# Four convolution layers in one kernel: transfers of the diagonal layer, its edge products and the last halves' statistics rearranged

**Profiler page.** One profiled execution on the slowest core, in us unless ns is written; L12 is line 12 of the kernel. 1 busy time (PEld: TensorE's weight loads), 2 busy tenths in 40 slices (PEclk: granted clock), 3 DMA queues, 4 the chain that ended last, 5 costly groups with the idle time before them and its releaser, 6 DMA issues.

```text
span 3268.6 us, 123552 instructions
## 1 busy us (share of the span) xinstructions
PE 2811.5 (86%) x51470; PEld 1305.7 (40%) x51470; DVE 1459.2 (45%) x2600; ACT 1149.6 (35%) x1099; POOL 687.2 (21%) x2122
## 2 busy tenths in 40 slices
PE   0999869998699987999869998799987999779997
PEld 0354423555235432345324453233632445324453
DVE  5544345444445434444344453444534445344431
ACT  0433333423334233333333333333333333433334
POOL 2222212212122121221212212122121221212211
PEclk9999989999899998999989999899998999989998
DMA  7767487764877648777587675866767766687645
GB/s 262 210 185 193 157 316 206 194 188 162 315 191 204 198 172 310 184 193 214 201 280 181 179 227 214 266 181 173 215 244 248 183 177 198 274 242 182 164 123 208
DMA packets 115312, 687.63 MB, mean 210 GB/s; under 512 B 30976, under 2 KB 31616, under 8 KB 34048
## 3 DMA queue, kind: packets, MB, share of 16 engines
q0 software_dynamic: 56320, 339.54, 34.8%
q1 hardware_dynamic: 58368, 339.46, 34.0%
HBM read 137.01 MB, written 134.49 MB: 83 GB/s over the span
## 4 chain that ended last, share of the span: by engine, by line
PE 80%; DMA 7%; issue 6%; DVE 4%; ACT 1%; POOL 1%; DVEq 0%; SPq 0%; another core or an unknown queue 0%; ACTq 0%; POOLq 0%
PE psum L832 67%; PE psum L861 11%; DMA out<-image 4%; DMA image<-x 2%; DVE early_agg L631 1%; ACT image L514 1%; DVE stats L627 1%; DVE stats L626 1%; ACT image L530 1%; PE psum L878 0%; PE psum L960 0%; PE psum L935 0%; POOL root L368 0%; DMA image<-image 0%; DVE square_w L697 0%
## 5 line engine op out<-in xcount | busy, mean ns | idle before, releaser
L832 PE MATMUL psum<-image,square_w 64*32 64x512 f32 x40960 | 2259.9, 599 | 96.0 <-issue 64.3
L832 PEld LDWEIGHTS psum<-image,square_w 64*32 64x32 f32 x40960 | 1073.3, 107 | 1245.7 <-issue 1213.0
L514 ACT ACTIVATE image<-psum,square_offset 128x1024 f32<-128x1024 f32 x768 | 857.4, 1116 | 1613.4 <-PE psum L832 1410.7
L626 DVE BATCH_NORM_STATS2 stats<-image 128x6 f32<-128x512 f32 x768 | 533.1, 694 | 1169.7 <-ACT image L514 1168.7
L861 PE MATMUL psum<-image,diagonal_w 64*32 64x512 f32 x8192 | 499.4, 631 | 101.4 <-issue 72.1
L627 DVE BATCH_NORM_STATS2 stats<-image 128x6 f32<-128x512 f32 x768 | 519.5, 676 | 0.0
L407 POOL DMA_DIRECT2D image<-image x360 | 178.5, 496 | 1576.6 <-PE psum L832 847.1
L609 DVE BATCH_NORM_STATS2 raw_stats<-image 128x6 f32<-128x512 f32 x512 | 315.4, 680 | 335.6 <-DMA image<-x 321.2
L530 ACT ACTIVATE image<-psum,offset 128x1024 f32<-128x1024 f32 x232 | 251.1, 1112 | 381.6 <-DMA out<-image 182.3
L861 PEld LDWEIGHTS psum<-image,diagonal_w 64*32 64x32 f32 x8192 | 174.4, 111 | 400.7 <-issue 399.8
L409 POOL DMA_DIRECT2D image<-image x360 | 177.3, 492 | 20.3 <-issue 18.1
(11 more groups left out here) (81 smaller groups left out, 454.7 us busy)
## 6 DMA issues: line engine op xcount, KB each, us to landing
image<-image SPq DMA_DIRECT2D x752, 259.0 KB, 5.2
image<-image POOLq DMA_DIRECT2D x744, 259.0 KB, 5.2
image<-x POOLq DMA_DIRECT2D x128, 1036.0 KB, 11.1
out<-image SPq DMA_DIRECT2D x128, 1024.0 KB, 12.0
image<-image SPq DMA_DIRECT2D x16, 194.2 KB, 5.5
image<-image POOLq DMA_DIRECT2D x16, 194.2 KB, 4.3
image<-image POOLq DMA_DIRECT2D x32, 64.8 KB, 4.5
image<-image SPq DMA_DIRECT2D x16, 64.8 KB, 6.3
```

What stands on the lines that cost most here:

```text
L514: nc.scalar.activation(image[:, u, 2 * m:2 * m + 2, at:at + W], psum[:, n % 4, :, :], ACT.Identity, bias=square_offset[:, :], scale=1.0).t ...
L626: nc.vector.bn_stats(stats[:, u, 2 * m, :], image[:, u, 2 * m, at:at + W])
L832: last = nc.tensor.matmul(psum[Q * cg:Q * cg + Q, n % 4, h, :], *p[t], start=(t == 0), stop=(t == taps(layer) - 1), tile_position=(SIDE * ...
```

**Starting point.**

| | before |
|---|---|
| median of 3 runs | 3271.92 us (3270.18 to 3273.8) |
| profiled execution, its own time | 3270.29 us |
| span of the profile | 3268.6 us |
| mean granted TensorE clock | 0.942 of full speed |
| TensorE matmuls busy | 2811.5 us (86%) |
| VectorE / ScalarE / GpSimd busy | 1459.2 / 1149.6 / 687.2 us |
| chain of work that ended last | PE 80%, DMA 7%, issue 6%, DVE 4%, ACT 1%, POOL 1% |
| stores of the output | 128, median 12.0 us from issue to landing |
| loads of images | 128, median 11.1 us |

**Task.**

```python
def _gn(v, G=8, eps=1e-5):          # mean and variance over each pair of channels
    ...
    return ((g - m) / jnp.sqrt(s + eps)).reshape(v.shape)

x = x + _L0_conv_ref(_gn(x), w_experts, bias, fc_w, fc_b)  # 3x3, reflect padding; the kernel is a
                                                           # softmax-weighted mix of 3 experts per image
x = x + _L1_conv_ref(_gn(x), L1_conv_weight)               # 3x3, circular (written with FFTs)
x = x + _L2_conv_ref(_gn(x), L2_conv_weight)               # 3x3, circular
x = x + _L3_conv_ref(_gn(x), L3_conv_filter_w)             # 5 taps along the diagonal, zero padding
```

**Modification.**

- Statistics: for the last two halves (30 and 31) of a square layer, VectorE reads one PSUM bank of the half directly while ScalarE evicts the other one, then they swap; the offset is added to the mean afterwards. The long aggregation now covers 14 units and runs before half 28; unit 14 is folded in after half 29, unit 15 at the end. The copies between the group moments and the variance are fewer.
- Diagonal layer: the six edge columns of each row are copied by VectorE into a tile of their own once GpSimd has levelled all units; `edge_columns` reads this copy and moves from half 7 to half 21; `flat_diagonal`, from which the offset comes, moves ahead of half 0.
- The loads of the next image wait for that copy instead of for the edge products. Unit 14 of the next image goes to slot 18, and its load follows that of unit 15. Slot 15 replaces 18 as a staging slot, and the slots are taken in the order 0, 1, 0, 2, 1, 0, 2, ...
- The lower rows of the first three shifted copies of the next image are issued by ScalarE before half 30, no longer by SyncE among the stores of turns 12 to 14.
- The first image is loaded by SyncE and ScalarE in turn, where GpSimd issued it.

Core of the diff:

```diff
 HALVES = 2 * UNITS
 SLOTS = 25
-RAW_SLOTS = (20, 21, 22, 23, 24, *range(6, UNITS), 19)
-FIRST_SLOTS = (5, 4, 3, *(16, 17, 18) * 4)
+RAW_SLOTS = (20, 21, 22, 23, 24, *range(6, UNITS - 1), 18, 19)
+FIRST_SLOTS = (5, 4, 3, *(16, 17, 15) * 4)
 PAD = 4
 WP = 518
 LEAN = 3
...
 CAPTURE_SLOTS = (21, 22, 19)
-STAGE_SLOTS = (16, 17, 18)
+STAGE_SLOTS = (16, 17, 15)
 STAGES = len(STAGE_SLOTS)
+TURN_STAGE = (0, 1, 0, 2, 1, 0, 2, 1, 0, 2, 1, 0, 2, 1, 0, 2)
 EARLY = (0, 1, 2, 3, 4)
 EARLY_AT = (1, 3, 5, 7, 9)
...
 DIAGONAL_COLS = 8 * Q
-EDGE_AFTER = 7
+EDGE_AFTER = 21
+EDGE_TAPS = 6
 EDGE_COLS = 4 * UNITS + len(SEAM_REPLACES)
 SCRATCH = 4096
 GROUP_EPS = 1e-5
 DMA = 16
-SMALL_STEPS = 36
-WHOLE, FIRST_PART, LAST_PART = 0, 1, 2
+SMALL_STEPS = 54
+WHOLE, LAST_PART = 0, 1
+DIRECT = HALVES - 2
 
 
 def build(nc, x, experts, w12, w3, eye_square, eye_diagonal, averages, small, inside, out, edges):
...
             return image[:, slot, :, :].rearrange("p k w -> p (k w)")
 
         def stage_rows(turn):
-            return slot_run(STAGE_SLOTS[turn % STAGES])[:, 0:K * W]
+            return slot_run(STAGE_SLOTS[TURN_STAGE[turn]])[:, 0:K * W]
+
+        def first_lower(img, u):
+            return img * (LAYERS * HALVES) - HALVES + (2 * ORDER.index(FIRST_SLOTS[u] - 1) + 2)
 
         def padded_level(img, layer, units):
             return img * UNITS + (UNITS if layer == 0 and units > len(EARLY) else units)
...
                 sp.dma_start(rows_of(shifted(layer, u), 0 + Q, Q),
                              rows_of(native(layer, u + 1), 0, Q)).then_inc(lower_in[ring_of(u)], DMA)
 
-            def first_rows(following, u):
-
-                level = sp.to_reg(following * (LAYERS * HALVES) - HALVES + (2 * ORDER.index(FIRST_SLOTS[u] - 1) + 2))
-                sp.wait_ge(filled, 1)
-                sp.wait_ge(conv_done, level)
-                next_rows(following, 0, u)
-
             def capture(img, layer):
 
                 level = sp.to_reg(img * UNITS + 1)
...
                              edge_all[:, :]).then_inc(edge_out, DMA)
 
             sp.wait_ge(filled, 1)
+            for u in (*EARLY, *ARRIVAL)[0::2]:
+                sp.dma_start(slot_run(native(0, u)), dram_unit(x, 0, u)).then_inc(first_in[u], DMA)
             sp.dma_start(group_avg[:, :, :], averages).then_inc(consts_in, DMA)
             sp.dma_start(tiny[:, :], small).then_inc(consts_in, DMA)
             sp.dma_start(expert_w[:, :, :], experts).then_inc(consts_in, DMA)
             sp.dma_start(w12_in[:, :], w12).then_inc(consts_in, DMA)
-            sp.dma_start(eye_sq[:, :], eye_square).then_inc(wide_in, DMA)
-            sp.dma_start(w3_in[:, :], w3).then_inc(wide_in, DMA)
-            sp.dma_start(inside_sb[:, :, :, :, :], inside).then_inc(wide_in, DMA)
-            sp.dma_start(eye_dg[:, :], eye_diagonal).then_inc(wide_in, DMA)
+            sp.wait_ge(padded[0], UNITS)
             for u in range(RING):
                 next_rows(0, 0, u)
 
                             capture(img, layer)
                     end_rows(img, layer)
                 for turn in range(UNITS):
-                    if 12 <= turn < 12 + RING:
-                        with sp.If(img < N_IMG - 1):
-                            first_rows(img + 1, turn - 12)
                     store(img, turn)
                     if turn == EDGE_AFTER // 2:
                         store_edges(img)
...
             nc.gpsimd.memset(minus_half[:, :], -0.5).then_inc(filled, 1)
             pool.wait_ge(filled, 1)
             for u in (*EARLY, *ARRIVAL):
-                pool.dma_start(slot_run(native(0, u)), dram_unit(x, 0, u)).then_inc(raw_in[u], DMA)
-            for u in EARLY:
-                reflect_raw(0, u)
+                pool.wait_ge(first_in[u], DMA)
+                reflect_unit(u)
             for u in range(RING):
                 next_rows(0, 0, u)
-            for u in ARRIVAL:
-                reflect_raw(0, u)
             pool.wait_ge(var_eps_done, 1)
             nc.gpsimd.tensor_tensor(root[:, :], var_eps[:, :], minus_half[:, :], ALU.pow).then_inc(root_done, 1)
 
                 pool.wait_ge(level_done, level)
                 for n, u in enumerate([UNITS - 1, 0, 1, *range(UNITS - 2, 1, -1)]):
                     level_unit(img, n, u)
-                    if n == 2:
+                    if n in (2, 3):
                         with pool.If(img < N_IMG - 1):
-                            load_after(img, ARRIVAL[0], LAST - 1, HALVES - 1)
+                            load_after(img, ARRIVAL[n - 2], LAST - 1, HALVES - 1)
                 with pool.If(img < N_IMG - 1):
                     level = pool.to_reg(img + 1)
                     pool.wait_ge(filled, 1)
-                    pool.wait_ge(edge_conv, level)
-                    for i, u in enumerate(ARRIVAL[1:]):
+                    pool.wait_ge(edge_kept, level)
+                    for i, u in enumerate(ARRIVAL[2:]):
                         load_after(img, u, LAST, 2 * ORDER.index(native(0, u) - 1) + 1)
-                        if i >= 2:
-                            reflect_raw(img + 1, ARRIVAL[i - 2])
+                        if i >= 1:
+                            reflect_raw(img + 1, ARRIVAL[i - 1])
                     for u in range(RING):
                         first_rows(img + 1, u)
                     for u in ARRIVAL[-3:]:
...
                 act.wait_ge(conv_done, level)
                 u, m = divmod(n, 2)
                 at = PAD - LEAN if layer == LAST - 1 else PAD
+                if n >= DIRECT:
+                    nc.scalar.activation(image[:, u, 2 * m, at:at + W], psum[:, n % 4, 0, :], ACT.Identity,
+                                         bias=square_offset[:, :], scale=1.0).then_inc(first_evicted, 1)
+                    level = act.to_reg(direct_level(img, layer, n))
+                    act.wait_ge(filled, 1)
+                    act.wait_ge(second_seen, level)
+                    nc.scalar.activation(image[:, u, 2 * m + 1, at:at + W], psum[:, n % 4, 1, :], ACT.Identity,
+                                         bias=square_offset[:, :], scale=1.0).then_inc(evicted, 1)
+                    return
                 nc.scalar.activation(image[:, u, 2 * m:2 * m + 2, at:at + W], psum[:, n % 4, :, :], ACT.Identity,
                                      bias=square_offset[:, :], scale=1.0).then_inc(evicted, 1)
...
                 nc.scalar.activation(stage_half(turn, 2 * m, 2), psum[:, n % TURNS, :, :].rearrange("p h w -> p (h w)"), ACT.Identity,
                                      bias=offset[:, 0:1], scale=1.0).then_inc(out_done, 1)
 
+            def first_rows(following, u):
+
+                level = act.to_reg(first_lower(following, u))
+                act.wait_ge(filled, 1)
+                act.wait_ge(conv_done, level)
+                level = act.to_reg(padded_level(following, 0, u + 2))
+                act.wait_ge(filled, 1)
+                act.wait_ge(padded[0], level)
+                act.dma_start(rows_of(shifted(0, u), 0, Q),
+                              rows_of(native(0, u), 0 + Q, Q)).then_inc(lower_in[ring_of(u)], DMA)
+                act.dma_start(rows_of(shifted(0, u), 0 + Q, Q),
+                              rows_of(native(0, u + 1), 0, Q)).then_inc(lower_in[ring_of(u)], DMA)
+
             def edge_halves(img):
 
                 level = act.to_reg(img + 1)
...
                                                 bias=offset[P - Q:P, i + 1:i + 2], scale=1.0)
                 last.then_inc(edge_done, 1)
 
+            act.wait_ge(filled, 1)
+            for u in (*EARLY, *ARRIVAL)[1::2]:
+                act.dma_start(slot_run(native(0, u)), dram_unit(x, 0, u)).then_inc(first_in[u], DMA)
+            act.dma_start(eye_sq[:, :], eye_square).then_inc(wide_in, DMA)
+            act.dma_start(w3_in[:, :], w3).then_inc(wide_in, DMA)
+            act.dma_start(inside_sb[:, :, :, :, :], inside).then_inc(wide_in, DMA)
+            act.dma_start(eye_dg[:, :], eye_diagonal).then_inc(wide_in, DMA)
             act.wait_ge(top_done, 1)
             nc.scalar.activation(expd[:, :], logits[:, :], ACT.Exp, bias=top[:, 1:2], scale=1.0,
                                  accum_out=total[:, 0:1]).then_inc(exp_done, 1)
...
                 act.wait_ge(offset_done, level)
                 for n in range(HALVES):
                     turn = n // 2
-                    if n % 2 == 0 and turn >= STAGES:
-                        level = act.to_reg(img * (out_uses(turn % STAGES) * DMA) + turn // STAGES * DMA)
+                    if n % 2 == 0:
+                        b = TURN_STAGE[turn]
+                        uses = TURN_STAGE[:turn].count(b)
+                        if uses > 0:
+                            level = act.to_reg(img * (out_uses(b) * DMA) + uses * DMA)
+                            act.wait_ge(filled, 1)
+                            act.wait_ge(x_out[b], level)
+                        else:
+                            with act.If(img > 0):
```

(135 more changed lines are left out.)

**Estimate beforehand.** TensorE was taken to bound the square layers, the DMA engines, once full, the diagonal layer. Savings of 36 us (boundaries), 25 us (diagonal layer) and 3 us (first loads) sum to 64 us, giving 3208 us, range 3178 to 3243 us.

**After the run.** Run time stayed within half a per cent, up by 0.19%.

The changed kernel took 3277.24 us (median of 14 runs, 3273.22 to 3280.57) against 3270.54 us before (14 runs): a ratio of 1.0019, 95% interval 1.0011 to 1.0028. The prediction was 3208 us.

A forecast was written before the change was run, and what follows sets the result against it.

The forecast's parts named there:

- ScalarE's issues at the end of the diagonal layer: Diagonal layer, right before ScalarE's last evictions: six transfers issued there cost some 3 us, at 0.58 us each.
- The start: Start of the kernel: loading the first image on two queues gives perhaps 3 us.
- Gain at the layer boundaries: Ends of square layers: 1.7 us saved at two boundaries per image, 1.1 us at the third; 4.5 us x 8 = 36 us.
- Gain in the diagonal layer: Diagonal layer: earlier loads and stores, less waiting and ScalarE's issues, save 3.5 us x 7 = 25 us net.
- The strongest way to a slower kernel: Image starts: shifted rows land too late, costing 77 us against 64 us gained, so 3285 us; chance of slower 0.06.

**Why the prediction was wrong.**

The prediction was 3208 us with 3178 to 3243 us as its range and a chance of 0.90 for faster; the measured time was 3277.2 us against 3270.5 us before. Most of its gains were real, but two costs of the same change took them all:

- **ScalarE's issues at the end of the diagonal layer: the step of the cost was mis-sized.** The change moved six transfers of the next image's shifted rows from SyncE to ScalarE, ahead of its last two evictions. The prediction charged them with some 3 us, at 0.58 us each (six of which are 3.5 us), the duration of one issued by SyncE at 847.07 us. In the second image ScalarE's six took from 878.00 to 889.42 us, 11.4 us, one of them 2.95 us, ahead of the last two evictions and of the exponential on which the next image's weights wait; at the seven image ends they took 9.0 to 11.4 us. With these transfers issued by SyncE again, and nothing else changed, the kernel took 3249.8 us, 27.5 us less. A higher price was there to read before the change: SyncE's last such transfer among the same stores, at 857.42 us, took 1.80 us. With SyncE as issuer they took up to 3.4 us as well; what differs is that on SyncE only stores stood behind them, on ScalarE the last evictions and the exponential. The Trainium skill, "DMA: Bandwidth & Descriptors", section "Rules for kernel authors", says that spreading transfers over SyncE, ScalarE and GpSimd gives no bandwidth and only saves the issuing sequencer's time. The trace agrees on the bandwidth at the image ends: the DMA engines' share was 0.99 from 878.0 to 889.4 us with ScalarE as issuer, and 1.01 from 866 to 876 us with SyncE. It adds the other side: the issue time is not saved but moved, here to the engine on the critical path.

- **The start: a step with the wrong sign.** The prediction took 3 us of gain from loading the first image through two queues. The loads did land earlier, the last at about 45 us instead of 62 us. But the diff also placed the constants behind eight loads on SyncE's queue, and VectorE waits for the constants before its first statistics. A constant of 3.5 KB landed 39.4 us after its issue, the statistics began at 48.89 us instead of 14.07 us, and the first layer began at 98.24 us instead of 75.74 us: 22.5 us lost. With the constants issued first, and nothing else changed, the kernel took 3250.9 us, 26.3 us less, and the first layer began at 71.02 us, 4.7 us earlier than before the change: the forecast gain was there once the order was right. The Trainium skill, "DMA: Bandwidth & Descriptors", section "Queues, rings and completion order", says that each DMA engine consumes the descriptors of one ring in their order. By that rule, what is queued last comes through last, however small it is, and the trace agrees: the four constants landed between 45.3 and 48.9 us, behind the last image load.

These two are the main cause. With both undone together, called the kernel with both repairs below, it took 3222.5 us, 54.8 us less than the changed kernel and 0.985 of the time before: the two effects add up (27.5 + 26.3 = 53.8 us), and the result lies within the range that was predicted for the whole change.

The rest of the prediction's sum:

- **Gain at the layer boundaries, forecast at 36 us: right in kind, too large.** The gap from the start of the last half's eviction to the next layer's first matmul fell, in the mean of eight images, from 7.54 to 6.02 us at the first boundary, from 7.56 to 6.26 us at the second, and from 6.96 to 6.51 us at the third, where 1.1 us had been forecast: 26 us in all. Part of it was lost inside the layers. Behind the shorter gap the granted clock of TensorE was lower at the start of the third layer, 0.87 instead of 0.91 over its first 20 us in the second image, and the three square layers, each from its first to its last matmul, took 283.6 us per image instead of 282.8 us, 6 us in all. With the old statistics and the long aggregation put back into the kernel with both repairs, it took 3241.0 us, 18.5 us more, though the gaps grew by 28.2 us.

- **Gain in the diagonal layer, forecast at 25 us net: there once ScalarE's issues are gone, but not shown to come from the loads.** The DMA engines' share in the stretch where it had been 0.67 rose to 0.94. With SyncE issuing the rows, the time from half 0 of the diagonal layer to the next image's first matmul is 93.0 us in the mean of seven, against 96.4 us before the change: 3.3 us each. With the loads gated by the edge products again, and these back behind half 7, the kernel with both repairs took 3245.2 us, 22.7 us more. In that run the last image's stage, which has no loads, grew by 2.4 us, nearly as much as the 2.6 us of the others. So the place of the edge products is a rival to the earlier loads, and no run changed the one without the other. The stores were forecast to begin 2.5 us sooner, and they begin 1.3 us sooner: in the second image the first store was issued 7.85 us after half 0 instead of 9.12 us.

- **The strongest way to a slower kernel**, that the shifted rows land too late, was not what happened. In the second image the last of ScalarE's six transfers, issued at 888.18 us, landed 5.1 us later, and the first matmul that reads such rows began at 900.40 us. The exponential came 4.6 us later in the stage than before (89.9 against 85.3 us from half 0), because of the issues, and from it to the first matmul it took 8.8 us, less than the 11.8 us before.

Open: what TensorE waits for between the new weights and its first matmul of an image (4.56 us after the change, 7.52 us before, in the second image; the profile names nothing). From 895.9 to 900.4 us, in that wait of the changed kernel, the DMA engines moved five packets, all on the queues that the profile calls "instruction". So in that image it is neither rows nor stores that land late; that it is the loading of instructions is not shown. With the rows on SyncE the wait was longer (6.20 us in that image), and so took back part of what ScalarE's relief gave: in the mean of seven image ends, 7.6 us earlier at the exponential became 4.7 us at the first matmul. The new order of the staging slots, in which the third turn waits for the first store, was not tried apart either; in the second image ScalarE stood idle for 1.04 us at that wait.

**What to carry to other kernels.**

A transfer costs its issuing engine time, and the price must be read in the place and order in which it will be issued: transfers of the same size took 0.6 us in one place and 2 to 3 us in another of the same stage. So the issuer has to be an engine on which nothing critical stands behind it. When bulk loads move to another queue, look at what already stood in that queue and who waits for it: small transfers that gate an engine's first instruction go ahead of the bulk. A sum whose gains mostly come true still needs every moved issue followed in the program order of its new engine.

**What was not expected of the hardware.**

- Issuing a 259 KB transfer inside SBUF took ScalarE (L550, the second of each pair) 0.61 to 3.41 us, median 2.14 us, in 21 cases at the image ends. With SyncE as issuer the same transfer took 0.58 to 3.42 us, median 2.4 us, in the same 21 places, and 0.60 us in the median of all 360 in the kernel.
- A high share of the DMA engines alone does not make an issue slow. Before the change the issue at 847.07 us took 0.58 us, with their share at 1.01 from 844 to 850 us. The first of ScalarE's six took 0.55 to 0.60 us at all seven image ends, the one directly behind it 2.14 to 3.41 us.
- Behind eight image loads, the first constant took SyncE 0.46 us to issue, each of the next three about 4 us (3.92 us for 3.5 KB); ahead of the loads the same 3.5 KB took 0.43 us.
- The six issues that were started 4.2 us earlier in the stage took 14.2 us instead of 11.4 us in all, and ended only 1.4 us earlier.
- A shorter pause of TensorE between two layers came with a lower granted clock at the start of the next one: 0.86 against 0.91 of full speed over its first 20 us.
